# Down halves of a feed-forward summed in DRAM by adding transfers instead of on VectorE

### Which function is being tuned?

```python
def fp4_linear(x, w):
    xq = fp4_quant_dequant(x)          # blocks of 16 along the last dim
    wq = fp4_quant_dequant(w)
    return jnp.einsum('bsk,nk->bsn', xq, wq)

def _L0_ffn_ref(x, w_gate, w_up, w_down):      # x (4, 4096, 1024), I = 2816
    gate = fp4_linear(x, w_gate)
    y = fp4_linear(x, w_up)
    h = _silu(gate) * y
    return fp4_linear(h, w_down)

xn = _layernorm(x, axis=-1)
x = x + _L0_attn_ref(xn, ...) + _L0_ffn_ref(xn, ...)
```

### What does the change do?

In parts 2 and 3 the row buffer is no longer loaded from `racc`, and VectorE no longer adds the down half to it. ScalarE copies each down half from PSUM into the row buffer, and GpSimd issues a transfer that adds the whole buffer to the tile's rows of `racc` in DRAM. Two such transfers may be under way. Part 1 is as before. `project_out` goes on with semaphores of the stage ahead of it.

```diff
-                    sp.dma_start(out=rt[u % 5][:], in_=(x_own if u < NO else racc)[tt * 128:(tt + 1) * 128, :]).then_inc(
+                    sp.dma_start(out=rt[u % 5][:], in_=x_own[tt * 128:(tt + 1) * 128, :]).then_inc(
                         f_r[u % 5].up(16), 16)
...
-                    for u in range(NU):
+                    for u in range(NO):
                         if r == half1_at[u] + 1:
                             store_sum(sp, u)
...
-                    for u in range(NU):
+                    for u in range(NO):
                         if r == max(at[u], half1_at[u - 5] + 3 if u >= 5 else 0):
                             load_sum(sp, u)
...
-                for r in range(NC + 3):
+                def add_to_sum(pool, u):
+                    tt, m = u % NO, u - NO
+                    if m < NO:
+                        pool.wait_ge(f_st[m % 5].sem, 16 * (m // 5 + 1))
+                    else:
+                        pool.wait_ge(f_ad[(m - NO) % 2].sem, 16 * ((m - NO) // 2 + 1))
+                    if m >= 2:
+                        pool.wait_ge(f_ad[m % 2].sem, 16 * (m // 2))
+                    pool.wait_ge(f_e.sem, 2 * (m + 1))
+                    pool.dma_start(out=racc[tt * 128:(tt + 1) * 128, :], in_=rt[u % 5][:],
+                                   accum_op=ALU.add).then_inc(f_ad[m % 2].up(16), 16)
+
+                for r in range(ROUNDS):
+                    for u in range(NO, NU):
+                        if r == half1_at[u] + 2:
+                            add_to_sum(pool, u)
                     c = r - 3
-                    if c >= 0:
+                    if 0 <= c < NC:
...
                     for u in unit_at(half0_at, r - 1):
-                        add_down(v, u, 0)
+                        if u < NO:
+                            add_down(v, u, 0)
...
                     for u in unit_at(half1_at, r):
-                        add_down(v, u, 1)
+                        if u < NO:
+                            add_down(v, u, 1)
...
                     pe.wait_ge(w_ev.sem, at[u] + 1)
-                    if 2 * u + h >= 1:
+                    if 2 * u + h > 2 * NO:
+                        pe.wait_ge(f_e.sem, 2 * (u - NO) + h)
+                    elif 2 * u + h >= 1:
                         pe.wait_ge(f_s.sem, 2 * u + h)
...
+                def take_down(act, u, h):
+                    if h == 0 and u < NO + 5:
+                        act.wait_ge(f_st[u % 5].sem, 16 * (u // 5))
+                    elif h == 0:
+                        act.wait_ge(f_ad[(u - 5 - NO) % 2].sem, 16 * ((u - 5 - NO) // 2 + 1))
+                    act.activation(out=rt[u % 5][:, h * CH:(h + 1) * CH], in_=ps_d[:], func=AF.Copy)._wait_ge(
+                        f_dn.sem, 2 * u + h + 1).then_inc(f_e.up())
...
                     if r - 1 in z_of:
                         turned(act, z_of[r - 1])
+                    for u in unit_at(half0_at, r - 1):
+                        if u >= NO:
+                            take_down(act, u, 0)
+                    for u in unit_at(half1_at, r):
+                        if u >= NO:
+                            take_down(act, u, 1)
                     for u in unit_at(seg1_at, r):
                         silu(act, u, 1)
```

More of the change, by code:

```diff
@@ L274, in quantise_and_feed @@
         f_s = Sem(nc, "f_dve_sum")
+        f_e = Sem(nc, "f_act_down")
+        f_ad = [Sem(nc, f"f_add{j}") for j in range(2)]
         f_st = [Sem(nc, f"f_st{j}") for j in range(5)]
@@ L343, in load_sum @@
                         sp.wait_ge(f_st[u % 5].sem, 16 * (u // 5))
-                    if u >= NO:
-                        sp.wait_ge(f_st[(u - NO) % 5].sem, 16 * ((u - NO) // 5 + 1))
-                    sp.dma_start(out=rt[u % 5][:], in_=(x_own if u < NO else racc)[tt * 128:(tt + 1) * 128, :]).then_inc(
+                    sp.dma_start(out=rt[u % 5][:], in_=x_own[tt * 128:(tt + 1) * 128, :]).then_inc(
                         f_r[u % 5].up(16), 16)
@@ L501, in add_down @@
                     r = rt[u % 5][:, h * CH:(h + 1) * CH]
-                    if h == 0 and u < NO:
+                    if h == 0:
                         v.wait_ge(n_r.sem, u + 1)
-                    elif h == 0:
-                        v.wait_ge(f_r[u % 5].sem, 16 * (u // 5 + 1))
                     v.tensor_tensor(r, ps_d[:], r, ALU.add)._wait_ge(f_dn.sem, 2 * u + h + 1).then_inc(f_s.up())
@@ L746, in _ @@
                             cast(act, k)
-        return f_st + g_st
+        return f_st + f_ad + g_st
     class Projection:
@@ L1896, in _, with project_out @@
                         s_h.sem, k + 1).then_inc(s_hc.up())
-        return chunks[-1][0] // 128
-    def project_out(T0, NO, oww):
+        return chunks[-1][0] // 128, o_sum, o_st
+    def project_out(T0, NO, oww, o_sum, o_st):
+        summed = o_sum.n
+        o_st = o_st + [Sem(nc, "q_st2")]
         ymt = [sb(f"c4_ymt{j}", [128, ET, 128], BF16) for j in range(3)]
@@ L1905, in project_out @@
         o_pe = Sem(nc, "o_pe_last")
-        o_sum = Sem(nc, "o_dve_last")
-        o_st = [Sem(nc, f"q_st{j}") for j in range(3)]
         with nc.Block() as blk:
@@ L1920, in _ @@
                     if i >= 2:
-                        sp.wait_ge(o_sum.sem, i - 1)
+                        sp.wait_ge(o_sum.sem, summed + i - 1)
                         sp.dma_start(out=out[(tt - 2) * 128:(tt - 1) * 128, :], in_=rtile[(i - 2) % 3][:]).then_inc(
@@ L1924, in _ @@
                 for i in (NO - T0 - 2, NO - T0 - 1):
-                    sp.wait_ge(o_sum.sem, i + 1)
+                    sp.wait_ge(o_sum.sem, summed + i + 1)
                     sp.dma_start(out=out[(T0 + i) * 128:(T0 + i + 1) * 128, :], in_=rtile[i % 3][:]).then_inc(
@@ L1935, in _ @@
                     if i >= 3:
-                        pe.wait_ge(o_sum.sem, i - 2)
+                        pe.wait_ge(o_sum.sem, summed + i - 2)
                     for et in range(ET):
@@ L1961, in program @@
         oww = sb("c4_oww", [128, ET, D], BF16)
-        last = scan_own(NO, NPRE * 128, oww, None if NPRE else late)
+        last, o_sum, o_st = scan_own(NO, NPRE * 128, oww, None if NPRE else late)
         free_to(1)
-        project_out(last, NO, oww)
+        project_out(last, NO, oww, o_sum, o_st)
         free_to(0)
```

### Where does the old version spend its time?

The page is one execution under the profiler, slowest core; times in us unless marked ns, Lnnn a source line. Parts: engine busy times, 40 slices in busy tenths (PEclk is TensorE's granted clock), DMA queues, the critical chain, the costliest instruction groups (busy, mean ns, idle before and its releaser), DMA issues. The chain is left out here.

```text
span 2970.4 us, 62543 instructions; the slowest of 8 cores (2890.0 to 2970.4 us)
## 1 busy us (share of the span) xinstructions
PE 1998.9 (67%) x22744; PEld 1289.3 (43%) x22744; DVE 2469.8 (83%) x2431; ACT 2238.8 (75%) x2859; POOL 2202.7 (74%) x1734
## 2 busy tenths in 40 slices
PE   1256677886998666666666666665667766677776
PEld 0123344443444355555555555553334433344443
DVE  7786689855888678888888888887999999889994
ACT  6986667642555489889988998887888888788882
POOL 6776678772567567876677667717999999898893
PEclk9987799999999767676667666667899899888888
DMA  6755668886333561000000010015211000522222
GB/s 205 233 181 194 210 215 296 260 250 214 140 144 138 173 161 29 25 26 24 35 20 21 20 39 20 20 36 129 84 32 35 27 27 25 112 70 71 79 81 93
DMA packets 175679, 311.39 MB, mean 105 GB/s; under 512 B 34741, under 2 KB 98698, under 8 KB 173450
## 3 DMA queue, kind: packets, MB, share of 16 engines
q1 hardware_dynamic: 175370, 307.28, 33.5%
HBM read 216.66 MB, written 90.58 MB: 103 GB/s over the span
## 5 line engine op out<-in xcount | busy, mean ns | idle before, releaser
L1854 DVE TENSOR_TENSOR_SCAN s_hb<-s_ab,h_sb,s_psu 128x896 f32<-128x896 f32 (+1 forms) x512 | 820.8, 1663 | 75.4 <-PE s_psu L1633 65.4
L1895 POOL TENSOR_TENSOR s_hcb<-s_hb,s_Crep 128x896 bf16<-128x896 f32 (+1 forms) x512 | 766.3, 1528 | 111.1 <-DVE s_hb L1854 99.0
L1385 DVE SCALAR_TENSOR_TENSOR pf_E<-pf_E,pf_psu 128x1344 f32<-128x1344 f32 x482 | 732.7, 1552 | 130.6 <-ACT pf_E L1294 85.8
L1294 ACT ACTIVATE pf_E<-pf_D,A_sb 128x1344 f32<-128x1344 f32 x482 | 661.2, 1425 | 71.3 <-DVE pf_E L1385 68.7
L1206 PE MATMUL pf_psu<-pf_Bd,pf_dxT 128*128 128x64 bf16 x10080 | 522.6, 223 | 281.4 <-DVE pf_E L1385 277.7
L1206 PEld LDWEIGHTS pf_psu<-pf_Bd,pf_dxT 128*128 128x128 bf16 x10080 | 470.8, 117 | 347.8 <-issue 345.5
L1816 ACT ACTIVATE s_ab<-s_dt,A_sb 128x896 f32<-128x896 f32 (+1 forms) x512 | 439.3, 871 | 36.4 <-DVE s_hb L1854 34.7
L1633 PE MATMUL s_psu<-s_Bd,s_dxT 128*128 128x64 bf16 x5632 | 275.5, 202 | 194.8 <-DVE s_hb L1854 177.1
L1633 PEld LDWEIGHTS s_psu<-s_Bd,s_dxT 128*128 128x128 bf16 x5632 | 235.8, 104 | 337.1 <-issue 316.5
L490 DVE SCALAR_TENSOR_TENSOR w_x<-w_big,w_x 128x1024 f32<-128x1024 f32 (+1 forms) x224 | 258.9, 1156 | 35.3 <-ACT w_big L723 31.1
L1643 PE MATMUL s_psy<-s_hcb,eye_sb 128*128 128x512 bf16 (+1 forms) x768 | 263.3, 408 | 29.6 <-POOL s_hcb L1895 28.2
(11 more groups left out here) (159 smaller groups left out, 3804.6 us busy)
## 6 DMA issues: line engine op xcount, KB each, us to landing
w_xl<-x_pre SPq DMA_DIRECT2D x42, 512.0 KB, 4.3
sxc<-c_xc SPq DMA_DIRECT2D x48, 448.0 KB, 2.8
pf_xct<-sxc SPq DMA_DIRECT2D x15, 1344.0 KB, 6.1
racc<-f_r SPq DMA_DIRECT2D x33, 512.0 KB, 5.8
w_x<-wg SPq DMA_DIRECT2D x22, 512.0 KB, 6.6
w_xl<-x_own SPq DMA_DIRECT2D x22, 512.0 KB, 4.6
w_x<-wu SPq DMA_DIRECT2D x22, 512.0 KB, 6.6
f_r<-racc SPq DMA_DIRECT2D x22, 512.0 KB, 7.7
```

What stands on the lines that cost most here:

```text
L1294: act.activation(out=Eb[k % 4][:], in_=Db[et % 2][:, t0:t0 + CW], func=AF.Exp, scale=A_sb[:, col:col + 1])._wait_ge(b_cs.sem, et + 1).then ...
L1385: v.scalar_tensor_tensor(Eb[k % 4][:], Eb[k % 4][:], 1.0, ps_u[k % 2][:, 0:CW], ALU.mult, ALU.mult, accum_out=acc[:, col, c:c + 1])._wait_ ...
L1854: v.tensor_tensor_scan(hb[k % 4][:, 0:width(w)], ab[k % 4][:, 0:width(w)], ps_u[k % 2][:, 0:width(w)], h0_sb[:, col:col + 1], ALU.mult, AL ...
L1895: pool.tensor_tensor(hcb[k % 4][:, 0:wd], hb[k % 4][:, 0:wd], Crep[:, n, 0:wd], ALU.mult)._wait_ge(s_h.sem, k + 1).then_inc(s_hc.up())
```

### How long did it take before?

| what | value |
|---|---|
| time, median of 3 runs | 3048.09 us (2976.53 to 3067.24) |
| profiled execution: its time, its span | 2971.95 us, 2970.4 us (core 3) |
| spans of cores 0 to 7 | 2890.0, 2968.1, 2890.7, 2970.4, 2895.5, 2969.7, 2892.4, 2966.3 us |
| busy share of the span on core 3 | PE 67%, DVE 83%, ACT 75%, POOL 74% |
| additions of down halves on core 3 | 66, median 682 ns, starts from 206.2 to 703.4 us |
| loads of `racc` into the row buffers on core 3 | 22, the first at 418.1, the last at 689.3 us |
| the same on core 0 | 42, the first at 468.8, the last at 929.2 us |

### What was expected?

The odd cores set the end, and the single bank of the down halves was expected to decide. On core 3, 25 us in part 3 and 16 us in part 2 made about 41 us: 2972 becomes 3013 us, range 2965 to 3080.

### Did it help?

Run time went up by 2.5%.

The change made the kernel slower: ratio 1.0249 (95% interval 1.0228 to 1.0271). The profiled execution spans 3042.7 us on its slowest core against 2970.4 before. The median of six runs, 3091.55 us, also holds runs in which one die ran at a lower granted clock; the ratio leaves those out on both sides and compares 2971 to 2977 us with 3045 to 3053.

A forecast was written before the change was run, and what follows sets the result against it.

The forecast's parts named there:

- the mechanism: Parts 2 and 3, core 3: ScalarE's copy behind eviction, SiLU and Abs starts the second down half 2.7 us later.
- core 0 would lose more: Core 0, with 42 units: its time grows by some 97 us to 2987 us, still behind core 3.
- The term that was mis-sized: part 2: Part 2, core 3: the same delay of the second half, less VectorE's relief, 1.5 us per unit, 16 us.
- the delay of part 3: Part 3, core 3: the later second half costs 2.3 us per unit, 25 us over 11 units.
- a relief of VectorE: Core 3: two additions of 0.68 us per unit leave VectorE; only part 2's 15 us come from a full engine.
- The 0.4 us that was taken off per unit: Part 3, core 3: another wait should vanish, cutting the 2.7 us delay by 0.4 us to 2.3 us per unit.
- GpSimd's issues: Parts 2 and 3: one issue per unit that no row prices, on GpSimd, already at 123 of 140 us in part 2.

### Why the kernel became slower, and by more than forecast

**The main cause.** Both down halves of a unit share one PSUM bank, so TensorE starts the second when the first has been taken out. The change gave that work to ScalarE, at a place in its fixed order behind the eviction of the turned tile, the SiLU and the Abs, and behind the weight casts of the round before. In parts 2 and 3 of core 3, TensorE's wait for the bank rose from 24.5 to 76.2 us, and down and gate matmuls, slowed behind these waits, took 26 us more; the stage ended at 777.6 instead of 703.4 us, and that is the loss of 72 us in the span. With the copy of the first half moved to the start of ScalarE's round, and nothing else changed, the wait fell to 32.5 us and the ratio from 1.0249 to 1.0054. With the copy right behind the eviction it was 1.0102, with 51.2 us of waiting.

**What the prediction had right.** It forecast a slower kernel, by about 41 us, and the mechanism: the copy stands in ScalarE's order behind the eviction, the SiLU and the Abs, so the second half starts some 2.7 us later. In the first unit of part 3 the trace after shows that chain: TensorE is idle for 2.86 us instead of 0.48, and the second half starts 4.93 us after the first instead of 2.55, 2.4 us later. It also held that core 0 would lose more, yet stay behind core 3: 97 us forecast, 119 measured (2890.0 to 3008.9).

**The term that was mis-sized: part 2.** The prediction put 16 us there, 1.5 per unit: the delay of part 3, less a relief of VectorE, whose 136 busy of 140 us looked like the limit that the change would loosen. For part 3 it put 25 us. On core 3 the two parts divide where the first down half of part 3 starts; before:

```profile
444.64 1.67 PE L571 MATMUL f_psd<-wall,f_hqT 128*128 128x512 bf16 x7
...
632.65 1.67 PE L571 MATMUL f_psd<-wall,f_hqT 128*128 128x512 bf16 x7
```

and after:

```profile
446.02 1.67 PE L588 MATMUL f_psd<-wall,f_hqT 128*128 128x512 bf16 x7
...
690.36 1.67 PE L588 MATMUL f_psd<-wall,f_hqT 128*128 128x512 bf16 x7
```

| us on core 3 | before | after | longer by | forecast |
|---|---|---|---|---|
| part 2, from its first down half to that of part 3 | 188.0 | 244.3 | 56.3 | 16 |
| part 3, from there to taking out the last half | 70.8 | 87.2 | 16.5 | 25 |

So part 2 lost 5.1 us per unit. Of its 56 us, 38 are longer waits for the bank (10.5 to 48.6 us) and 21 slower down and gate matmuls; shorter waits return about 2. Part 3 was put too high, 25 us where 16.5 were lost, 5 of them by slower matmuls: the delay read from its first unit was charged for all eleven, but in the last eight ScalarE has less work ahead of the copy and TensorE's single waits are 2.42 us and less. The 0.4 us that was taken off per unit, for a wait that should vanish, was there in three units of part 3 only. The two errors have opposite signs, and it is luck that one hides part of the other in the sum. (The prediction also took everything after 560 us for part 3; the last three units of part 2 run there.) Two things were wrong in the sum for part 2, beside the clock below:

- The weight casts. The prediction read ScalarE's order from a unit of part 3 and applied it to part 2, where the first half ends while ScalarE is still in the round before. In the fourth unit six casts of 1.85 us together lie ahead of the eviction, and the second half starts 6.99 us after the first instead of 3.59. No run took the casts away; that they hold up the copy is read from the order of the trace, and with the copy first in its round it still stood behind them.
- The relief that was to pay for part of it. VectorE was busy for nearly all of the stretch from 420 to 560 us, but so was TensorE's time full there: 111 us busy, 10.6 waiting for the bank and 16.9 for ScalarE's SiLU:

```profile
PE f_psg L555 <- ACT f_h L678: 16.9, 10, 2.5
```

After the change it was VectorE that waited: its wait for the SiLU, over both parts, rose from 15.1 to 105.0 us. That its relief gave core 3 nothing is inferred from these waits; no run gave the relief alone.

**The term that was absent: the clock.** After the long waits the second half runs at the lower of TensorE's two levels. In the fourth unit of part 2, after 4.87 us of waiting, seven matmuls of 512 columns take 3.14 us, and the next group starts 2.94 us after their start, 0.42 us a matmul, which is 1.2 GHz; the first half takes 1.67 us. The granted clock (the third number from the end) is 1.00 in the first half and 0.50 in the second:

```profile
503.04:504.70 1.66, 1.66 (x13) 0.81 (x11) 1.56 (x3) 1.46 (x2) 1.58 (x2) 1.00 1.02 369
510.03:513.00 2.97, 2.97 (x8) 1.02 (x9) 2.06 (x2) 0.00 (x0) 2.37 (x3) 0.50 0.90 285
```

Over parts 2 and 3 the mean of a down matmul went from 378 to 451 ns and that of a gate matmul from 358 to 385, 26 us together, and the granted clock fell from 0.99 to 0.89 and 0.91. The less waiting, the less of this: with the copy first the mean of a down matmul was 389 ns, with VectorE copying 378. But the length of a wait alone does not say whether the clock falls. With the copy first, two waits of 2.42 us had a different end:

```profile
479.19 1.67 PE L588 MATMUL f_psd<-wall,f_hqT 128*128 128x512 bf16 x7 [2.42 <-ACT f_r L671]
...
493.83 2.60 PE L588 MATMUL f_psd<-wall,f_hqT 128*128 128x512 bf16 x7 [2.42 <-ACT f_r L671]
```

In the Trainium skill, "TensorE: Matmul & The Clock Gate", section "Loop structure matters more than you think", a loop that empties PSUM with a copy by VectorE, and whose next matmuls follow at once, is given as one that keeps TensorE warm, and a long wait for a transfer before each matmul as what makes it cold; here a copy out of PSUM that came late, with 4.87 us of waiting, made it cold as well.

**What is not told from noise: the adding transfers.** The prediction noted that GpSimd's issues had no price in any row. Each takes about 0.89 us of GpSimd's queue, and GpSimd waited 47.6 us for the copies, but the loss is not theirs: with plain stores from SyncE in their place the kernel stayed at 1.0262 of before, and with VectorE copying the halves and GpSimd still adding them it took 1.0034 (0.9997 to 1.0072).

**What stays open.** With the copy first, the even cores gain: core 0 spans 2875.5 us against 2890.0. Its TensorE waits 22.8 us for the bank instead of 30.6, and 6.7 us of waiting for VectorE's product are gone: together the gain of 14.5. The odd cores, which set the time, still lose: core 3's wait for the bank is 32.5 us against 24.5, and it takes its last half at 714.2 us, 11 of the 22 us by which its span exceeded the one before. Another 4 lie behind it: the last adding transfer waited for an earlier one and was issued at 720.1, and the next stage's matmuls began 15.5 us after that last half instead of 11.5. The remaining 7 were not followed.

### What carries over to other kernels?

Before work is moved from a busy engine to an idler one, find who waits for its result and where in the new engine's fixed order it will stand: a 0.6 us copy cost 74 us because it freed the only bank of two back-to-back matmul groups. Put such a copy first in the order, and read that order in each stage, since one stage's extra work (here the weight casts) changes what lies ahead of it. An engine that is 97% busy isn't the limit by that alone: count its relief only as far as it shortens a wait of the engine that carries the stage. On core 3 no such gain was seen; on core 0, with the copy first, the shorter waits of TensorE were the whole gain.

### What did the runs show of the hardware that was not expected?

TensorE's clock came down behind waits for one bank within an otherwise busy stage: matmuls ran at 0.42 us per 512 columns behind a wait of 4.87 us, and behind waits of 2.42 us once at full speed and once partly at the lower level. That was a third of the loss (26 of 74 us). Transfers that add a 512 KB buffer onto rows in DRAM, issued by GpSimd, landed in a median of 6.6 us, against 4.9 us for the plain stores of part 1; what they cost the kernel was not told from noise (1.0034, 0.9997 to 1.0072, with VectorE copying).
